# Convolution taps of a Mamba layer moved from VectorE to ScalarE and GpSimd, one core of Trainium2

## The chip, the cores and the metric

The kernel runs on one core of one Trainium2 chip. The metric is the device time of one launch in microseconds (us), the median of three runs. Below, an engine is named as the profile names it: PE is TensorE (PEld its weight loads), DVE is VectorE, ACT is ScalarE, POOL is GpSimd, SP is SyncE.

## What is computed

A graph convolution is followed by a Mamba layer, both with a residual, on 8192 tokens of 256 features. Cut to what matters here:

```python
x = x + adj @ (layernorm(x) @ gnn_weight) + gnn_bias        # adj is 8192 x 8192
h = layernorm(x) @ W_fc1.T + b_fc1
u, z = split(h @ W_in.T)                                    # 1024 channels each
u = sum(u_pad[:, k:k + L] * conv_w[:, k] for k in range(4)) + conv_b   # four taps in time
u = silu(u)
dt, B, C = split(u @ W_xproj.T)
delta = softplus(dt @ W_dt.T + b_dt)
h_t = exp(delta_t * A) * h_(t-1) + (delta_t * u_t) * B_t    # scan, 16 states a channel
y = (sum over states of h_t * C_t + u * D) * silu(z)
x = x + (y @ W_out.T) @ W_fc2.T + b_fc2
```

## The kernel before, in words

A first stage normalises the tokens, multiplies them by `gnn_weight` and writes the result (`support`) to HBM; the products of the linear layers around the Mamba layer are folded into `wc` (input side), `wo` (output side) and the bias column `bcin`. Then the tokens are taken in 32 **chunks** of 256, features on the partitions, time along the free dimension. One pass over a chunk has 64 **slots**: 8 tiles of 128 channels by 8 pairs of states. Every engine has the same program written out by hand, slot by slot, for two chunks, in a loop over the 16 pairs of chunks. In one pass three chunks are in work: the scan of a chunk, the preparation of the following one (`pieces`, `softplus`, `read_bc`: normalisation, u, z, convolution, Silu, delta, B and C), and the product with `adj` (`gnn`) for the one after that.

What each engine does for the scan, with the waits that order it:
- POOL makes the scan's input for two slots at once (`product`, L452), three items of two slots ahead, then adds the carried state to its first column (`carry_in`, L463). A product waits until the scan four items earlier has read its buffer (`BX_RING` = 4).
- ACT makes the decay factors three slots ahead (`exps`, L597), two instructions a slot, into one of four PSUM banks. In an odd slot it waits there until DVE has finished the pair of slots before (`st_done`).
- DVE scans a pair of slots (L850), multiplies by C (L860) and copies the last state (L862); every eighth slot adds the skip (L867) and gates (L875).
- PE sums over the states by transposes (`sums`, L1070), turns the result back (`turn_back`, L1079) and fills the rest with products of `adj` (L1054). How many of these stand in each slot is fixed at build time by `gnn_schedule`, from `tensor_work` and `vector_work`, which give an assumed work of PE and DVE in each slot.

The preparation sits in fixed slots, named by constants. The change touches these: for each of the four groups g of two channel tiles, PE multiplies u (L1128, slot `AT_U` + 4g) and z (`AT_Z` + 4g) into two PSUM banks. ACT copies u with its bias into `uraw` (L632), which has three columns of history in front, and writes the first tap into the bank (L638). DVE adds the other three taps, six instructions a group (L910): the last two write `u`. PE's next group of u waits for the semaphore `u_conv` of these. After the fourth group, in slot `AT_SILU` = 34, ACT loads a table, does Silu on z (L652) and u (L654), and loads the first table again (L655). PE's product with `W_xproj` (L1136) starts in slot `AT_XP` = 39, and `xd`, its split in three bf16 parts and softplus follow (`AT_XD`, `AT_SPLIT`, `AT_DT`). POOL copies the last three columns of `uraw` to its front for the next chunk (L432, slot `AT_SILU` + 3).

## Time and profile before

| | |
|---|---|
| median of 3 runs | 4822.18 us (4822.15 to 4822.63) |
| the profiled execution, its own time | 4825.73 us |
| its span, first to last instruction | 4823.5 us |
| DVE busy | 4420.1 us, 92% |
| PE busy | 4265.3 us, 88%; mean granted clock 0.941 |
| ACT busy | 3170.8 us, 66% |
| POOL busy | 3011.3 us, 62% |
| DMA | 120 GB/s over the span |

The shares of busy time are means over the first stage, the 32 passes and the last output. Busy PE is not PE at its peak, since matmuls overlap. A pass is followed best from one DVE instruction that occurs once in it to the next: the multiplication that ends the normalisation (`xc<-xc,m`, L896, slot 16).

### The profile page before, as it was taken

Reading aid. Unit: us, or ns where it says so; the run is one execution under the profiler, and the core shown is the slowest. Engines: PE = TensorE matmul, PEld = TensorE weight load, DVE = VectorE, ACT = ScalarE, POOL = GpSimd, SP = SyncE. Lnnn points to the kernel's source line nnn. Section 1 sums busy time; section 2 is a strip of 40 time slices with the busy share of each in tenths; the row PEclk is TensorE's granted clock in tenths of the full one; section 3 lists DMA queues with packets and bytes.
Section 4 is the critical chain, followed back from the end, with each engine's and each line's share of the span. In section 5 each row is a group of like instructions: output and inputs, shape, how many; then the busy total and the mean of one; then the engine's idle time right before and its main releaser. Section 6 shows DMA issues by size and latency. Waiting matters only on the chain.

```text
span 4823.5 us, 79085 instructions
## 1 busy us (share of the span) xinstructions
PE 4265.3 (88%) x22912; PEld 3583.8 (74%) x22912; DVE 4420.1 (92%) x5009; ACT 3170.8 (66%) x7216; POOL 3011.3 (62%) x2794
## 2 busy tenths in 40 slices
PE   7989999898989989988989989898989989898864
PEld 6877777777777777777777777777777777777754
DVE  5059999999999999999999999999999999999998
ACT  2057766666776666677666667766676766767773
POOL 0046666666666666666666666666666666667665
PEclk9999999999999999999999999999999999999977
DMA  6444433333434334333333343433433433334300
GB/s 229 162 148 127 131 123 119 119 123 128 127 120 132 114 119 132 120 126 125 127 118 123 123 126 125 128 117 117 126 129 124 132 121 114 126 124 127 99 1 5
DMA packets 311047, 585.42 MB, mean 121 GB/s; under 512 B 34736, under 2 KB 34992, under 8 KB 309968
## 3 DMA queue, kind: packets, MB, share of 16 engines
q1 hardware_dynamic: 310480, 578.99, 37.1%
q8 instruction: 218, 3.57, 0.3%
q14 instruction: 349, 2.86, 0.2%
HBM read 562.08 MB, written 16.78 MB: 120 GB/s over the span
## 4 chain that ended last, share of the span: by engine, by line
PE 40%; DVE 25%; issue 18%; ACT 13%; POOL 1%; DMA 1%; DVEq 1%; ACTq 0%; SPq 0%; POOLq 0%
DVE hx L850 15%; PE g L1054 14%; PE y L1070 9%; PE m L1128 5%; ACT hx L597 5%; PE m L1089 4%; DVE m L910 3%; ACT bc L723 2%; DVE state L862 2%; PE m L1136 2%; PE m L1165 1%; PE m L1150 1%; ACT u L654 1%; DVE u L910 1%; DVE y L867 1%
## 5 line engine op out<-in xcount | busy, mean ns | idle before, releaser
L452 POOL TENSOR_TENSOR bx<-du,bc 128x1024 f32<-128x1024 f32 x1024 | 2420.6, 2364 | 1347.3 <-DVE hx L850 1120.5
L597 ACT ACTIVATE hx<-delta,a_neg 128x256 f32<-128x256 f32 x4096 | 1747.8, 466 | 1080.8 <-DVE state L862 1052.6
L850 DVE TENSOR_TENSOR_SCAN hx<-hx,bx 128x1024 f32<-128x1024 f32 x1024 | 2344.1, 2289 | 51.8 <-issue 26.8
L1054 PE MATMUL g<-adj_sb,sup_sb 128*128 128x256 f32 x8192 | 2044.2, 395 | 1.2 <-DVE x1n L840 1.0
L1054 PEld LDWEIGHTS g<-adj_sb,sup_sb 128*128 128x128 f32 x8192 | 1561.4, 201 | 195.4 <-DMA sup_sb<-support 2.4
L860 DVE TENSOR_TENSOR pr<-hx,bc 128x1024 f32<-128x1024 f32 x1024 | 1253.3, 1224 | 50.9 <-DVE hx L850 18.8
L1070 PE MATMUL y<-ident,pr 128*128 128x128 f32 x8192 | 1122.4, 282 | 42.2 <-DVE y L875 41.4
L1070 PEld LDWEIGHTS y<-ident,pr 128*128 128x128 f32 x8192 | 994.6, 146 | 163.5 <-issue 78.4
L1128 PE MATMUL m<-xc,wc 128*128 128x256 f32 x2048 | 500.0, 387 | 104.4 <-DVE u L910 92.5
L1128 PEld LDWEIGHTS m<-xc,wc 128*128 128x128 f32 x2048 | 376.2, 191 | 196.0 <-DVE u L910 129.4
L1165 PE MATMUL m<-xs,pick 96*128 96x256 bf16 x1024 | 187.3, 299 | 113.9 <-ACT bc L723 71.4
L723 ACT ACTIVATE bc<-m 128x512 f32<-128x512 f32 x512 | 275.8, 593 | 18.2 <-PE m L1165 16.1
L1079 PE MATMUL y<-ident,yt 128*128 128x128 f32 x512 | 112.8, 305 | 186.9 <-ACT yt L730 186.9
L730 ACT ACTIVATE yt<-y 128x256 f32<-128x256 f32 x256 | 97.1, 379 | 262.5 <-PE y L1070 262.2
L1089 PE MATMUL m<-y,wo 128*128 128x256 f32 x1024 | 245.1, 383 | 3.1 <-DVE y L875 2.6
L1079 PEld LDWEIGHTS y<-ident,yt 128*128 128x128 f32 x512 | 68.0, 151 | 234.8 <-ACT yt L730 219.6
L1165 PEld LDWEIGHTS m<-xs,pick 96*128 96x128 bf16 x1024 | 91.4, 104 | 202.2 <-ACT bc L723 125.3
L910 DVE SCALAR_TENSOR_TENSOR m<-uraw,cols,m 128x256 f32<-128x256 f32 x512 | 217.0, 480 | 17.3 <-ACT m L638 17.3
L1089 PEld LDWEIGHTS m<-y,wo 128*128 128x128 f32 x1024 | 187.0, 191 | 30.9 <-issue 6.5
L463 POOL TENSOR_TENSOR bx<-bx,ex 128x4 f32<-128x4 f32 x1024 | 208.9, 204 | 0.0
L486 POOL TENSOR_TENSOR delta<-delta,spl 128x512 f32<-128x512 f32 x128 | 163.0, 1274 | 32.2 <-DVE delta L924 29.9
L867 DVE SCALAR_TENSOR_TENSOR y<-u,cols,y 128x256 f32<-128x256 f32 x256 | 123.6, 483 | 59.0 <-PE y L1079 58.4
(94 smaller groups left out, 3096.5 us busy)
## 6 DMA issues: line engine op xcount, KB each, us to landing
adj_sb<-adj_g SPq DMA_DIRECT2D x1024, 256.0 KB, 2.7
sup_sb<-support SPq DMA_DIRECT2D x1024, 256.0 KB, 3.1
delta<-x_tok SPq DMA_DIRECT2D x16, 512.0 KB, 3.9
support<-y SPq DMA_DIRECT2D x16, 512.0 KB, 2.9
xin<-x_fm SPq DMA_DIRECT2D x32, 256.0 KB, 2.7
out<-ob SPq DMA_DIRECT2D x32, 256.0 KB, 2.0
bc<-w_in_t SPq DMA_DIRECT2D x2, 2048.0 KB, 11.8
bx<-w_out SPq DMA_DIRECT2D x2, 1024.0 KB, 10.1
```

The lines of the kernel that those rows point to most:

```text
L452: pool.tensor_tensor(bx[:, j % BX_RING, :].rearrange("p (a t) -> p a t", t=T), v, bc[:, 0, ITEM * q:ITEM * q + ITEM, :].rearrange("p n (a ...
L463: pool.tensor_tensor(head, head, ex0[:, d, 2 * ITEM * q:2 * ITEM * (q + 1)], ALU.add).then_inc(bx_done, 1)
L597: ins = act.activation(h_bank[i % EX_RING][:, a * T:(a + 1) * T], delta[:, d, :], ACT.Exp, scale=a_neg[:, n:n + 1])
L723: act.activation(bc[:, w, np_, :], m_bank[(G_BC + w) % 2][:, :], ACT.Copy).then_inc(bc_done, 1)
L850: dve.tensor_tensor_scan(hs, hs, bx[:, r, o:o + SG * 2 * T], 0.0, ALU.mult, ALU.add).then_inc(scan_done, 1)
L860: dve.tensor_tensor(pr[:, r:r + SG, :], hx[:, b:b + SG, :], bc[:, 1, np_:np_ + SG, :], ALU.mult).then_inc(pr_done, 1)
L910: dve.scalar_tensor_tensor(acc if j < TAPS - 1 else u[:, h, e, :], uraw[:, e, j:j + T], cols[:, w:w + 1], acc, ALU.mult, ALU.add).then_inc ...
L1054: ins = pe.matmul(g_bank[:, f * T:(f + 1) * T], sup_sb[:, r % RING, kt % KL * F + f * P:kt % KL * F + (f + 1) * P], adj_sb[:, r % RING, kt ...
L1070: ins = pe.matmul(y_bank[:, b * P:(b + 1) * P], pr[:, i % PR_RING, a * T + b * P:a * T + (b + 1) * P], ident[:, :], start=(np_ == 0 and a ...
L1089: ins = pe.matmul(m_bank[G_O % 2][:, f * T:(f + 1) * T], wo[:, d, f * P:(f + 1) * P], y2[:, d, :], start=(d == 0), stop=(d == E - 1))
L1128: ins = pe.matmul(m_bank[base % 2][:, a * T:(a + 1) * T], wc[:, f, e * P:(e + 1) * P], xc[:, f, :], start=(f == 0), stop=(f == FH - 1))
L1165: ins = pe.matmul(m_bank[(G_BC + w) % 2][:, a * T:(a + 1) * T], pick[:, row:row + 1].to_broadcast([96, P]), xs[0:96, :], start=True, stop= ...
```

## The change

The convolution no longer runs on DVE. ACT reads the PSUM bank of u four times per channel tile and writes all four taps, each scaled by its weight: three into a new buffer `scaled` with three columns of history, the last into `u`. The bias goes through each tap in a table `tap_b`, which POOL makes once (two small instructions before the first pass). POOL then adds the three buffers, shifted by 0, 1 and 2 columns, to `u`, one instruction for two channel tiles. PE's next group of u waits for ACT (`u_raw`), and no longer for DVE. ACT's work on u is spread over two slots per group. The constants move: `AT_U` 18 to 17 (and `AT_Z` with it), `AT_SILU` 34 to 35, `AT_XP`, `AT_XD`, `AT_SPLIT` and `AT_DT` one slot later, with POOL's history copy. `vector_work` loses the term of the taps, so `gnn_schedule` gives other counts: of the 128 products of `adj` in a pass, 39 stand in slots 17 to 39 where 47 stood, and 8 more in the others.

```diff
--- before.py
+++ after.py
@@ -98,15 +98,15 @@
 AT_VAR = 14
 AT_RSTD = 15
 AT_XN = 16
-AT_U = 18
-AT_TAPS = AT_U + 2
+AT_U = 17
+AT_ADD = AT_U + 3
 AT_Z = AT_U + 2
 UZ_STEP = 4
-AT_SILU = AT_U + UZ_STEP * (E // 2)
-AT_XP = 39
-AT_XD = 44
-AT_SPLIT = 45
-AT_DT = 46
+AT_SILU = AT_U + UZ_STEP * (E // 2) + 2
+AT_XP = 40
+AT_XD = 45
+AT_SPLIT = 46
+AT_DT = 47
 AT_BC = 57
 BC_OVER = AT_BC + PAIRS - SLOTS
 AT_DT_LAST = BC_OVER
@@ -134,7 +134,7 @@
     w = 0.44 * len(sums_at(i)) + 0.25 * (i % PAIRS == AT_BACK)
     w += 1.72 * (AT_OUT <= i < AT_OUT + 4)
     w += 0.86 * (i in (AT_MEAN, AT_VAR))
-    w += 1.72 * (i in range(AT_U, AT_SILU, 2))
+    w += 1.72 * (i in range(AT_U, AT_U + 2 * E, 2))
     w += 0.86 * (AT_XP <= i < AT_XP + 4) + 0.86 * (i in range(AT_DT, AT_DT + 3 * (E // 2 - 1), 3) or i == AT_DT_LAST)
     w += 0.44 * (i >= AT_BC or i < BC_OVER)
     return w
@@ -145,7 +145,6 @@
     w = 1.85
     w += 0.8 * (i % PAIRS == AT_GATE) + 0.6 * (i == AT_STORE) + 0.8 * (i == AT_GREAD)
     w += 0.6 * (i in (AT_MEAN + 1, AT_XN))
-    w += 1.26 * (AT_TAPS <= i < AT_SILU and (i - AT_TAPS) % UZ_STEP < 2)
     w += 1.2 * (i - 3 in range(AT_DT, AT_DT + 3 * (E // 2 - 1), 3) or i - 3 - LAST_SLACK == AT_DT_LAST)
     return w
 
@@ -199,7 +198,7 @@
         z = sb("z", [P, 2, E, T])
         delta = sb("delta", [P, E, T])
         du = sb("du", [P, E, T])
-        uraw = sb("uraw", [P, E, HIST + T])
+        scaled = sb("scaled", [P, HIST, E, HIST + T])
         y2 = sb("y2", [P, E, T])
         xd = sb("xd", [P, T])
         xr1, xr2 = xc[:, 0, :], xc[:, 1, :]
@@ -217,6 +216,7 @@
         wxp = sb("wxp", [P, E, P])
         wdt = sb("wdt", [P, DI])
         cols = sb("cols", [P, C_ALL])
+        tap_b = sb("tap_b", [P, E, TAPS])
         a_neg = sb("a_neg", [P, E * NS])
         bcin = sb("bcin", [P, 2 * E])
         ident = sb("ident", [P, P])
@@ -280,7 +280,7 @@
         ln_xn = sem("ln_xn")
         held = sem("held")
         u_raw = sem("u_raw")
-        u_tap = sem("u_tap")
+        tap_b_set = sem("tap_b_set")
         u_conv = sem("u_conv")
         u_hist = sem("u_hist")
         z_raw = sem("z_raw")
@@ -418,7 +418,7 @@
             pool.memset(big[:, :], BIG).then_inc(consts_set, 1)
             pool.memset(ones[:, :], 1.0 / F).then_inc(consts_set, 1)
             pool.memset(state[:, :, :], 0.0).then_inc(st_zero, 1)
-            pool.memset(uraw[:, :, 0:HIST], 0.0).then_inc(st_zero, 1)
+            pool.memset(scaled[:, :, :, 0:HIST], 0.0).then_inc(st_zero, 1)
 
             pool.wait_ge(consts_set, 4)
             pool.wait_ge(w_small, SP_SMALL)
@@ -466,9 +466,20 @@
 
                 if i == AT_SILU + 3:
 
-                    pool.wait_ge(u_conv, count(s, h, 3 * E, 3 * E))
-                    tail, head = uraw[:, :, T:T + HIST], uraw[:, :, 0:HIST]
+                    pool.wait_ge(u_conv, count(s, h, HIST * E // 2, HIST * E // 2))
+                    both = scaled[:, :, :, :].rearrange("p j e t -> p (j e) t")
+                    tail, head = both[:, :, T:T + HIST], both[:, :, 0:HIST]
                     copy(head, tail).then_inc(u_hist, 1)
+                for g in range(E // 2):
+                    j = i - AT_ADD - UZ_STEP * g
+                    if 0 <= j < HIST:
+
+                        if j == 0:
+                            pool.wait_ge(u_raw, count(s, h, E, 2 * g + 2))
+                        else:
+                            pool.wait_ge(u_conv, count(s, h, HIST * E // 2, HIST * g + j))
+                        uu = u[:, h, 2 * g:2 * g + 2, :]
+                        pool.tensor_tensor(uu, uu, scaled[:, j, 2 * g:2 * g + 2, j:j + T], ALU.add).then_inc(u_conv, 1)
                 if i in (AT_SPLIT + 2, AT_SPLIT + 5):
                     was, rest = (xd[:, :], xr1) if i == AT_SPLIT + 2 else (xr1, xr2)
                     pool.wait_ge(split, count(s, h, SPLITS, i - AT_SPLIT))
@@ -519,6 +530,11 @@
                 chunk(s, 0)
                 chunk(s, 1, following)
 
+            pool.wait_ge(fold_out, FOLDS)
+            taps = cols[:, C_CONVW:C_CONVW + E * TAPS].rearrange("p (e j) -> p e j", j=TAPS)
+            pool.tensor_tensor(tap_b[:, :, :], taps, bcin[:, 0:E].unsqueeze(2).to_broadcast([P, E, TAPS]), ALU.mult).then_inc(tap_b_set, 1)
+            pool.wait_ge(tap_b_set, 1)
+            pool.tensor_tensor(tap_b[:, :, TAPS - 1], tap_b[:, :, TAPS - 1], cols[:, C_CONVB:C_CONVB + E], ALU.add).then_inc(tap_b_set, 1)
             for i in range(SLOTS):
                 pieces(0, 0, i)
             start_tile(0, 0, 0)
@@ -621,24 +637,23 @@
                     act.wait_ge(ln_log, count(s, h, 1, 1))
                     act.activation(rstd, rstd, ACT.Exp, scale=-0.5).then_inc(ln_rstd, 1)
                 for g in range(E // 2):
-                    if i == AT_U + UZ_STEP * g + 1:
-                        act.wait_ge(p_mm, count(s, h, GROUPS, G_U + 2 * g + 1))
-                        if g == 0 and isinstance(s, int) and s == 0 and h == 0:
-                            act.wait_ge(st_zero, 2)
-                        elif g == 0:
-                            act.wait_ge(u_hist, count(s, h, 1, 0))
-                        for a in range(2):
+                    for a in range(2):
+
+                        if i == AT_U + UZ_STEP * g + 1 + a:
+                            if a == 0:
+                                act.wait_ge(p_mm, count(s, h, GROUPS, G_U + 2 * g + 1))
+                                if g == 0 and isinstance(s, int) and s == 0 and h == 0:
+                                    act.wait_ge(st_zero, 2)
+                                    act.wait_ge(tap_b_set, 2)
+                                elif g == 0:
+                                    act.wait_ge(u_hist, count(s, h, 1, 0))
                             e = 2 * g + a
-                            act.activation(uraw[:, e, HIST:HIST + T], m_bank[G_U % 2][:, a * T:(a + 1) * T], ACT.Identity,
-                                           bias=bcin[:, e:e + 1]).then_inc(u_raw, 1)
-                        act.wait_ge(u_raw, count(s, h, E, 2 * g + 2))
-
-                        for a in range(2):
-                            e = 2 * g + a
-                            ins = act.activation(m_bank[G_U % 2][:, a * T:(a + 1) * T], uraw[:, e, 0:T], ACT.Identity,
-                                                 scale=cols[:, C_CONVW + e * TAPS:C_CONVW + e * TAPS + 1],
-                                                 bias=cols[:, C_CONVB + e:C_CONVB + e + 1])
-                            ins.then_inc(u_tap, 1)
+                            for j in range(TAPS):
+                                to = u[:, h, e, :] if j == TAPS - 1 else scaled[:, j, e, HIST:HIST + T]
+                                n = C_CONVW + e * TAPS + j
+                                ins = act.activation(to, m_bank[G_U % 2][:, a * T:(a + 1) * T], ACT.Identity,
+                                                     scale=cols[:, n:n + 1], bias=tap_b[:, e, j:j + 1])
+                            ins.then_inc(u_raw, 1)
                     if i == AT_Z + UZ_STEP * g + 1:
                         act.wait_ge(p_mm, count(s, h, GROUPS, G_Z + 2 * g + 1))
                         for a in range(2):
@@ -650,7 +665,7 @@
                     uu = u[:, h, :, :].rearrange("p a t -> p (a t)")
                     zz = z[:, h, :, :].rearrange("p a t -> p (a t)")
                     act.activation(zz, zz, ACT.Silu).then_inc(silu_done, 1)
-                    act.wait_ge(u_conv, count(s, h, 3 * E, 3 * E))
+                    act.wait_ge(u_conv, count(s, h, HIST * E // 2, HIST * E // 2))
                     act.activation(uu, uu, ACT.Silu).then_inc(silu_done, 1)
                     act.preload_act_table_set("natural_log_exp_and_others")
                 if i == AT_XD:
@@ -894,21 +909,6 @@
                     dve.wait_ge(ln_rstd, count(s, h, 1, 1))
                     r = rstd.unsqueeze(1).to_broadcast([P, FH, T])
                     dve.tensor_tensor(xc[:, :, :], xc[:, :, :], r, ALU.mult).then_inc(ln_xn, 1)
-                for g in range(E // 2):
-
-
-                    first = AT_TAPS + UZ_STEP * g
-                    if i == first:
-                        dve.wait_ge(u_tap, count(s, h, E, 2 * g + 2))
-                    if i in (first, first + 1):
-                        for n in range(3 * (i - first), 3 * (i - first) + 3):
-                            j, e = 1 + n // 2, 2 * g + n % 2
-                            if n >= 2:
-                                dve.wait_ge(u_conv, count(s, h, 3 * E, 6 * g + n - 1))
-                            w = C_CONVW + e * TAPS + j
-                            acc = m_bank[G_U % 2][:, n % 2 * T:n % 2 * T + T]
-                            dve.scalar_tensor_tensor(acc if j < TAPS - 1 else u[:, h, e, :], uraw[:, e, j:j + T], cols[:, w:w + 1],
-                                                     acc, ALU.mult, ALU.add).then_inc(u_conv, 1)
 
             def correct(s, h, g):
 
@@ -1119,7 +1119,7 @@
                             if off == 0 and g == 0:
                                 pe.wait_ge(ln_xn, count(s, h, 1, 1))
                             elif off == 0:
-                                pe.wait_ge(u_conv, count(s, h, 3 * E, 6 * g))
+                                pe.wait_ge(u_raw, count(s, h, E, 2 * g))
                             elif g > 0:
                                 pe.wait_ge(z_raw, count(s, h, E, 2 * g))
                             for a in range(2):
```

How the instructions now stand. On ACT, from the last group of u to the first exponentials after Silu (`hx<-delta,a_neg` are the exponentials, two a slot; `yt<-y` copies a summed tile for PE to turn back). Before:

```order
L597 ACTIVATE hx<-delta,a_neg 128x256 x4
L632 ACTIVATE uraw<-m,bcin 128x256 x2
L638 ACTIVATE m<-uraw,cols 128x256 x2
L597 ACTIVATE hx<-delta,a_neg 128x256 x4
L646 ACTIVATE z<-m,bcin 128x256 x2
L597 ACTIVATE hx<-delta,a_neg 128x256 x2
L652 ACT_TABLE_LOAD
L652 ACTIVATE z<-z 128x2048
L654 ACTIVATE u<-u 128x2048
L655 ACT_TABLE_LOAD
L730 ACTIVATE yt<-y 128x256
L597 ACTIVATE hx<-delta,a_neg 128x256 x16
```

Now, from the second tile of the last group of u:

```order
L654 ACTIVATE scaled<-m,tap_b,cols 128x256 x3
L654 ACTIVATE u<-m,tap_b,cols 128x256
L613 ACTIVATE hx<-delta,a_neg 128x256 x2
L661 ACTIVATE z<-m,bcin 128x256 x2
L613 ACTIVATE hx<-delta,a_neg 128x256 x4
L745 ACTIVATE yt<-y 128x256
L613 ACTIVATE hx<-delta,a_neg 128x256 x2
L667 ACT_TABLE_LOAD
L667 ACTIVATE z<-z 128x2048
L669 ACTIVATE u<-u 128x2048
L670 ACT_TABLE_LOAD
L613 ACTIVATE hx<-delta,a_neg 128x256 x14
```

Silu used to stand behind the second slot of a pair (slot 34, after the exponentials of slot 37); it stands now between the two slots of a pair (slot 35, between the exponentials of slots 38 and 39), and behind the copy `yt`.

On POOL, in slots 20 to 27 (`bx<-du,bc` are the products for the scan, `bx<-bx,ex` the carried state, `ex<-ex,state` the start of a channel tile). Before:

```order
L452 TENSOR_TENSOR bx<-du,bc 128x1024
L463 TENSOR_TENSOR bx<-bx,ex 128x4
L439 TENSOR_TENSOR ex<-ex,state 128x16
L452 TENSOR_TENSOR bx<-du,bc 128x1024
L463 TENSOR_TENSOR bx<-bx,ex 128x4
```

Now:

```order
L452 TENSOR_TENSOR bx<-du,bc 128x1024
L463 TENSOR_TENSOR bx<-bx,ex 128x4
L482 TENSOR_TENSOR u<-u,scaled 128x512 x2
L452 TENSOR_TENSOR bx<-du,bc 128x1024
L463 TENSOR_TENSOR bx<-bx,ex 128x4
L482 TENSOR_TENSOR u<-u,scaled 128x512
L452 TENSOR_TENSOR bx<-du,bc 128x1024
L463 TENSOR_TENSOR bx<-bx,ex 128x4
L482 TENSOR_TENSOR u<-u,scaled 128x512 x2
L439 TENSOR_TENSOR ex<-ex,state 128x16
```

Three additions stand between the products of every four slots; the first of them waits for ACT, and every product behind it on POOL waits with it.

## Rows read from the trace of the kernel before

**Rows 1.** Windows: busy us (and instructions) of PE, PEld, DVE, ACT, POOL, then clock and DMA.

```profile
345.52:4585.42 4239.90, 3828.59 (x20860) 3223.56 (x20859) 4077.97 (x4473) 2939.62 (x6690) 2822.57 (x2611) 0.95 0.38 123
...
2463.49:2607.96 144.47, 130.50 (x698) 110.12 (x696) 136.10 (x151) 98.10 (x223) 94.11 (x88) 0.93 0.38 122
...
2607.96:2656.48 48.52, 40.66 (x217) 34.69 (x216) 47.61 (x64) 34.31 (x72) 27.13 (x25) 0.99 0.36 117
2656.48:2746.82 90.34, 84.79 (x482) 70.98 (x480) 88.25 (x88) 63.84 (x152) 66.97 (x63) 0.97 0.41 131
```

**Rows 2.** Timeline of DVE in one pass: start, duration, engine, line, operation, [wait].

```profile
2607.96 0.68 DVE L896 TENSOR_TENSOR xc<-xc,m 128x512 f32<-128x512 f32 x1
...
2645.57 1.65 DVE L910 SCALAR_TENSOR_TENSOR m<-uraw,cols,m 128x256 f32<-128x256 f32 x4
...
2647.92 2.29 DVE L850 TENSOR_TENSOR_SCAN hx<-hx,bx 128x1024 f32<-128x1024 f32 x1
...
2651.45 2.29 DVE L850 TENSOR_TENSOR_SCAN hx<-hx,bx 128x1024 f32<-128x1024 f32 x1
...
2655.45 0.49 DVE L867 SCALAR_TENSOR_TENSOR y<-u,cols,y 128x256 f32<-128x256 f32 x1 [0.38 <-PE y L1079]
...
2656.48 2.30 DVE L850 TENSOR_TENSOR_SCAN hx<-hx,bx 128x1024 f32<-128x1024 f32 x1
```

**Rows 3.** Timeline of ACT, the same pass, around Silu.

```profile
2648.10 1.28 ACT L652 ACT_TABLE_LOAD   x1
2649.40 1.91 ACT L652 ACTIVATE z<-z 128x2048 f32<-128x2048 f32 x1
2651.21 1.89 ACT L654 ACTIVATE u<-u 128x2048 f32<-128x2048 f32 x1
2653.12 1.28 ACT L655 ACT_TABLE_LOAD   x1
...
2654.70 3.25 ACT L597 ACTIVATE hx<-delta,a_neg 128x256 f32<-128x256 f32 x8
```

**Rows 4.** Groups by line and shape: busy us, mean ns of one, idle before.

```profile
L646 ACT ACTIVATE z<-m,bcin 128x256 f32<-128x256 f32 x256 | 104.7, 457 | 5.7 <-PE m L1128 5.7
...
L658 ACT ACTIVATE xd<-m 128x256 f32<-128x256 f32 x32 | 11.7, 366 | 4.7 <-PE m L1136 4.7
...
L486 POOL TENSOR_TENSOR delta<-delta,spl 128x512 f32<-128x512 f32 x128 | 163.0, 1274 | 32.2 <-DVE delta L924 29.9
...
L475 POOL TENSOR_TENSOR xc<-xd,xc 128x256 f32<-128x256 f32 x32 | 23.2, 726 | 59.7 <-ACT xc L670 59.7
...
L892 DVE TENSOR_TENSOR xc<-x1n,m 128x512 f32<-128x512 f32 x32 | 21.7, 677 | 9.4 <-PE m L1104 9.4
```

**Rows 5.** Timeline of POOL: a product in the window, then softplus of the same pass.

```profile
2640.87 2.37 POOL L452 TENSOR_TENSOR bx<-du,bc 128x1024 f32<-128x1024 f32 x1 [4.20 <-DVE hx L850]
...
2643.34 0.23 POOL L439 TENSOR_TENSOR ex<-ex,state 128x16 f32<-128x16 f32 x1
...
2682.41 1.28 POOL L486 TENSOR_TENSOR delta<-delta,spl 128x512 f32<-128x512 f32 x1
2683.76 1.27 POOL L489 TENSOR_TENSOR du<-delta,u 128x512 f32<-128x512 f32 x1
2684.99 2.36 POOL L452 TENSOR_TENSOR bx<-du,bc 128x1024 f32<-128x1024 f32 x1
```

**Rows 6.** Timeline of PE in the same pass.

```profile
2608.69 1.99 PE L1128 MATMUL m<-xc,wc 128*128 128x256 f32 x8 [0.43 <-DVE xc L896]
...
2613.77 4.05 PE L1054 MATMUL g<-adj_sb,sup_sb 128*128 128x256 f32 x18
...
2654.86 0.55 PE L1079 MATMUL y<-ident,yt 128*128 128x128 f32 x2 [4.68 <-ACT yt L730]
...
2662.01 1.03 PE L1136 MATMUL m<-u,wxp 128*128 128x256 f32 x4
```

**Rows 7.** Groups by line: DVE's skip additions and what they waited for.

```profile
L867 DVE SCALAR_TENSOR_TENSOR y<-u,cols,y 128x256 f32<-128x256 f32 x256 | 123.6, 483 | 59.0 <-PE y L1079 58.4
```

## The prediction

> **What bounds the kernel now.** I read the shares of busy time first, then windows of one pass, then the timelines of the four engines in that pass. From the multiplication that ends one normalisation (L896) in the first pass with a scan to the same one 30 passes later the trace counts 4239.9 us, so 141.3 us a pass, and VectorE is busy 96% of it [rows 1]. A pass falls in two parts. From L896 (slot 16) to the scan of slot 38, the first one behind Silu, are 48.52 us with VectorE busy in 47.6; this stretch has the same length in every pass. The rest of the pass takes 90.3 us with VectorE busy in 88.25 [rows 1]; passes with the loop's end in this rest are some 5 us longer (144.47 against 138.86 us). The convolution, Silu and all the moved steps that bear on a wait lie in the first part, so I count it on a clock that starts at L896, in us.
>
> **What VectorE loses.** The six tap instructions of a group hold VectorE from 2645.57 to the next scan at 2647.92: 2.35 us, four times a pass, 9.4 us [rows 2]. A pair of slots costs 3.53 us from scan to scan, and before the scan of slot 38 it waited 0.38 us for PE's transpose, which stood behind Silu's copy [rows 2]. Alone, VectorE would come to that scan at 48.5 - 9.4 - 0.4 = 38.7. All that follows asks what it waits for instead.
>
> **ScalarE.** It loses two copies and two taps a group and gains eight scaled evacuations. No row has one from PSUM to SBUF with a scale and a bias from SBUF. The same shape costs 366 ns with neither and 457 ns with one [rows 4], so 548 with both; consecutive instructions overlap by some 0.1 us (Silu of u starts 0.10 before that of z ends) [rows 3], which makes 0.46 each and 1.84 for the four of a slot. The ends are 0.36 (a second column costs nothing) and 0.55 (no overlap). Exponentials cost 0.82 a slot (eight in 3.25) [rows 3]. TensorE's first product of u comes 2.75 after L896 (start 0.73, 1.99 long) [rows 6]. From there ScalarE has 8 x 1.84 of taps, 16 slots of exponentials x 0.82, four pairs of z at 0.72 (0.457 less the overlap, twice) and two copies of 0.3 (what lies between the second table load and the exponentials): 31.3 us without a break, to 34.1. VectorE would be faster: the exponentials for slot 27 end at 16.1 where it could scan at 15.7, and those for slot 35 at 31.8 where it could at 31.2, so with the wait its scans fall back by 0.5 and 0.6. Slot 34 then ends at 35.4 (34.3 alone, plus 1.1).
>
> **Silu.** Before, it stood behind the second slot of a pair, with 7 us of scans, the output step and the taps ahead of VectorE's next need; so its 6.3 us cost 0.4. Now it stands between the exponentials of slots 38 and 39, and ScalarE may not begin those of 38 before VectorE has ended slot 34. From 35.4: the copy and one slot of exponentials to 36.6, the table and Silu of z (1.30 and 1.81) [rows 3] to 39.7. Silu of u also needs the last GpSimd addition.
>
> **GpSimd.** Per pass 12 additions of 128x512 appear. One over a whole row costs 1.27 us, and 1.35 to the next where that waits for it, 1.23 where not [rows 5]; two rows of 256 columns cost 2 x 0.73 = 1.46 [rows 4]. The new operand is two rows of 256 in a buffer of 259. I take 1.30, near the first, since the product L452 takes 2.36 for four rows of 256; the ends are 1.2 and 1.46. The first addition waits until ScalarE has done a whole group: 2.75 + 1.84 + 0.3 + 0.82 + 1.84 and 0.2 of waits = 7.75. Behind it GpSimd has no break: 12 additions (15.6 with their waits), 7 products with the carried state (2.47 each, 2640.87 to 2643.34) [rows 5] and two tile starts (0.4) end at 41.0. Its products stay in time: that of slot 36 is handed over at 34.4, VectorE asks at 35.4. VectorE's next tiles are then safe, as before GpSimd idled 4.2 us ahead of one product [rows 5].
>
> **The sum.** Silu of u starts at 41.0; 1.91 to the table, 1.30 with it [rows 3], 0.82 for slot 39 and a wait of 0.1 give the scan of slot 38 at 45.2. It was 48.5: 3.3 us gained. Of the 9.4 us taken from VectorE, 1.1 go back before slot 34 and about 5 in front of slot 38. Of 32 preparations 31 stand beside a scan (the first, with 4 groups of PE, ScalarE and VectorE in a row, loses as much as it gains): 31 x 3.3 = 102 us. The profiled execution took 4825.7 us by its own time (span 4823.5), 3.5 over the median of 4822.2; it becomes 4723, the median **4720**.
>
> A rule speaks against the place of the additions. An addition of 512 columns costs GpSimd 1274 ns, while a VectorE instruction of the same size takes 677 [rows 4]. The Trainium skill (GPSIMD Engine Reference, Engine selection) would leave elementwise additions to VectorE, GpSimd being about twice as slow with two inputs. The trace agrees, with a factor of 1.9. By the rule's factor an addition is 1.35 us, 12 x 0.05 later for Silu, which gives 4739 as an estimate from that page.
>
> **Costed at nothing.** TensorE: 8 products of `adj` (0.45 us each, 18 halves in 4.05) [rows 6] move from slots 17 to 39 to the others, 3.6 us. The rest has 5.5 us without PE [rows 1], and PE's product with `W_xproj` started 5.5 us after the scan of slot 38, behind a wait of 4.68 us on the copy that stood behind Silu [rows 6]; now it waits for Silu alone and can start a microsecond ahead of that scan. This covers the 3.6 us. PE's wait for u ends earlier, at ScalarE's tap instead of VectorE's. Softplus, the split and `xd` come one slot later: no work is added, a softplus group (3.3 us of ScalarE) now falls behind the second slot of a pair twice of three times, where it fell there once, which is the place with more time; B and C are read in the same slots. The history copy of 72 instead of 24 columns is behind the last addition, where GpSimd is idle again. SP issues the same DMAs; those of `adj` follow PE's counts with four loads in hand. If this cover is gone, the first rival is the price.
>
> **Rivals.**
> - *TensorE gives it back.* If PE does not come out of Silu earlier, its 3.6 us end up in VectorE's waits for transposes, now 58 us in the whole run [rows 7]. Half of it is 31 x 1.8 = 56 us, so 4776; all of it is 112 us, no change at 4825 to 4832. For it: PE is already busy 84.8 of 90.3 us [rows 1]. Against: the order above. Chance 0.15, a third of it with no change.
> - *ScalarE's taps cost 0.55.* The saturated stretch is 2.9 longer and Silu's start 2.5 later, past the additions: 46.4; with additions at 1.46 it is 47.6 and 4794. Chance 0.07.
> - *GpSimd sets the end, slower.* Each 0.1 us on an addition delays Silu, and with it the scan, by 1.2 us. From 1.30 + 3.3 / 12 = 1.58 us an addition the kernel is slower than before. A row shifted by one or two columns has no example in the trace; were it as dear as a product of 1024 columns (2.36) [rows 5], the scan would come at 57.9 and the time be 5011; halfway, at 1.97, it is 4870. For it: GpSimd has no slack in this stretch. Against: a fixed 1.27 for every 512-column row seen. Chance 0.11.
> - *Silu is hidden after all.* If additions were done before ScalarE needs them, the scan came at 43.9, 31 x 4.6 = 143 us, 4679; if nothing waited, at 38.7, 4518. Against: ScalarE's order fixes the first. Chance 0.05.
>
> **The numbers.** The forecast has 0.62, with a range of its own of 4690 to 4755 (scan of slot 38 between 44.3 and 46.3). Faster by over 0.2% (9.6 us, about what a measurement can tell) is 0.62 + 0.10 + 0.07 + 0.05 = 0.84, same 0.05, slower 0.11. From 4685 to 4812 the range holds all but the hidden Silu (0.04), no change and slower, 0.80.
>
> **What would show it.** Right: no tap on VectorE; evacuations of about 0.55 us; 12 additions of about 1.3 us a pass; a new idle time of some 5 us before one scan a pass, ended by ScalarE's exponentials; 45 us from the multiplication that ends the normalisation to that scan, and a rest still near 90. Wrong: a rest that grows (TensorE), additions beyond 1.5 us, or a stretch without that idle time.

## The result and the profile after

The changed kernel takes 4607.68 us (median of 4 runs, 4605.84 to 4612.08) against 4822.41 us for the kernel before (4822.15 to 4823.84): a ratio of 0.9555, 95% interval 0.9539 to 0.9572, so 214.7 us less. The forecast was 102 us less; the direction is right, the size is half of what came, and the time lies below the range.

Windows of the changed kernel: 30 passes from the first multiplication that ends a normalisation (now L911) to the 31st, then one pass in the two parts that the prediction uses (L911 to the scan of slot 38; the rest), then a rest that holds the loop's end. Columns as in [rows 1].

```profile
341.91:4375.06 4033.15, 3699.88 (x20855) 3108.38 (x20853) 3782.40 (x3752) 3141.10 (x7170) 3225.36 (x2971) 0.99 0.40 129
2493.43:2537.27 43.84, 42.22 (x239) 37.00 (x240) 38.35 (x39) 41.05 (x88) 39.65 (x35) 1.00 0.35 112
2537.27:2626.33 89.06, 80.31 (x459) 66.05 (x457) 87.66 (x89) 63.68 (x152) 67.77 (x66) 1.00 0.43 141
2401.76:2493.43 91.67, 80.45 (x459) 65.94 (x457) 87.80 (x89) 63.80 (x152) 67.80 (x66) 1.00 0.42 138
```

A pass is 4033.15 / 30 = 134.4 us; it was 141.3 [rows 1]. In this pass both parts are shorter: the stretch to slot 38 went from 48.5 to 43.8, and the rest, forecast as unchanged, from 90.3 to 89.1. PE's granted clock is 1.00 in the stretch and in both rests; in the pass before the change it was 0.99 in the stretch and 0.97 in the rest.

DVE around the stretch (answers to [rows 2]):

```profile
2493.43 0.68 DVE L911 TENSOR_TENSOR xc<-xc,m 128x512 f32<-128x512 f32 x1
...
2528.37 0.15 DVE L877 COPY state<-hx 128x4 f32<-128x4 f32 x1
...
2531.97 0.48 DVE L882 SCALAR_TENSOR_TENSOR y<-u,cols,y 128x256 f32<-128x256 f32 x1
...
2537.27 2.30 DVE L865 TENSOR_TENSOR_SCAN hx<-hx,bx 128x1024 f32<-128x1024 f32 x1 [4.36 <-ACT hx L613]
```

No tap is left on DVE, its skip addition no longer waits for PE, and a new idle time of 4.36 us stands before the scan of slot 38, ended by ACT's exponentials.

ACT, from the first evacuation to the exponentials behind Silu (answers to [rows 3]):

```profile
2496.27 1.48 ACT L654 ACTIVATE scaled<-m,tap_b,cols 128x256 f32<-128x256 f32 x3 [1.06 <-PE m L1128]
2497.63 0.57 ACT L654 ACTIVATE u<-m,tap_b,cols 128x256 f32<-128x256 f32 x1
2498.08 0.40 ACT L745 ACTIVATE yt<-y 128x256 f32<-128x256 f32 x1
...
2523.27 0.74 ACT L654 ACTIVATE u<-m,tap_b,cols 128x256 f32<-128x256 f32 x1
2523.72 1.05 ACT L613 ACTIVATE hx<-delta,a_neg 128x256 f32<-128x256 f32 x2
...
2528.55 0.88 ACT L613 ACTIVATE hx<-delta,a_neg 128x256 f32<-128x256 f32 x2 [1.16 <-DVE state L877]
...
2530.74 1.91 ACT L667 ACTIVATE z<-z 128x2048 f32<-128x2048 f32 x1
2533.05 1.91 ACT L669 ACTIVATE u<-u 128x2048 f32<-128x2048 f32 x1 [0.40 <-POOL u L482]
...
2536.28 2.47 ACT L613 ACTIVATE hx<-delta,a_neg 128x256 f32<-128x256 f32 x6
```

Silu of u starts 39.62 us after L911 and waited 0.40 us for GpSimd's last addition. The four evacuations of a slot hold ScalarE for 1.81 us, from the first start to the start of the next instruction (2496.27 to 2498.08).

POOL, the first additions of the pass and those of the last group, and the two kinds of 512-column addition by line (answers to [rows 4, 5]):

```profile
2501.17 2.53 POOL L482 TENSOR_TENSOR u<-u,scaled 128x512 f32<-128x512 f32 x2 [2.26 <-ACT u L654]
...
2526.79 2.35 POOL L482 TENSOR_TENSOR u<-u,scaled 128x512 f32<-128x512 f32 x2
...
2531.75 1.27 POOL L482 TENSOR_TENSOR u<-u,scaled 128x512 f32<-128x512 f32 x1
```
```profile
L482 POOL TENSOR_TENSOR u<-u,scaled 128x512 f32<-128x512 f32 x384 | 454.5, 1184 | 167.8 <-ACT u L654 157.4
...
L497 POOL TENSOR_TENSOR delta<-delta,spl 128x512 f32<-128x512 f32 x128 | 163.1, 1274 | 16.9 <-DVE delta L924 16.3
```

PE round Silu (answers to [rows 6]):

```profile
2526.16 3.19 PE L1054 MATMUL g<-adj_sb,sup_sb 128*128 128x256 f32 x14
2529.19 0.38 PE L1079 MATMUL y<-ident,yt 128*128 128x128 f32 x2
2529.41 4.05 PE L1054 MATMUL g<-adj_sb,sup_sb 128*128 128x256 f32 x18
...
2536.77 1.03 PE L1136 MATMUL m<-u,wxp 128*128 128x256 f32 x4
```

The product with `yt` (L1079), which waited 4.68 us before, waits for nothing, and the 18 halves of `adj` behind it take 4.05 us (each product of `adj` is two matmuls, here called halves). DVE's skip additions (answers to [rows 7], where 58.4 us went to this wait):

```profile
L882 DVE SCALAR_TENSOR_TENSOR y<-u,cols,y 128x256 f32<-128x256 f32 x256 | 123.1, 481 | 13.8 <-PE y L1079 13.8
```

**What is to be explained.** From the DVE timelines, the two parts of the 30 passes have these means (us); the last row is a pass's difference times the 31 passes that have a preparation beside a scan:

| kernel | median | stretch to slot 38 | rest | pass |
|---|---|---|---|---|
| before | 4822.4 | 48.51 | 92.82 | 141.33 |
| changed | 4607.7 | 43.83 | 90.61 | 134.44 |
| difference x 31 | 214.7 | 145 | 68 | 213 |

The stretch brought 1.4 us a pass more than the 3.3 forecast, the rest 2.2 us that were not forecast at all. For the rest there were three theories. **A**: the copy of the sums to `yt` for slot 35 now stands ahead of Silu, because Silu moved, and PE no longer waits behind it. **B**: the steps after Silu (the product with `W_xproj`, copies, split, softplus), one slot later, stand better. **C**: the new counts of `adj` products in each slot (no tap term in `vector_work`) do it.

### The profile page after: what moved, and what is told of

Its sections match the earlier page's. It is cut to its first block, busy times and chain, and to the rows that moved or that the text cites. A ratio compares the mean times of both kernels' runs of the same rounds, so it can differ in the third digit from the quotient of the medians.

```text
span 4607.3 us, 78557 instructions
## 1 busy us (share of the span) xinstructions
PE 4135.5 (90%) x22912; PEld 3468.1 (75%) x22912; DVE 4104.9 (89%) x4241; ACT 3385.9 (73%) x7728; POOL 3442.0 (75%) x3180
## 4 chain that ended last, share of the span: by engine, by line
issue 33%; DVE 23%; POOL 16%; ACT 16%; PE 10%; DMA 1%; DVEq 1%; ACTq 0%; POOLq 0%; SPq 0%
DVE hx L865 17%; POOL bx L452 8%; ACT hx L613 6%; POOL u L482 6%; PE g L1054 4%; DVE pr L875 2%; ACT bc L738 2%; PE y L1070 2%; ACT delta L701 1%; POOL bx L463 1%; ACT spa L708 1%; ACT spa L710 1%; DVE state L877 1%; ACT L670 1%; PE m L1089 1%
## 5 line engine op out<-in xcount | busy, mean ns | idle before, releaser
L613 ACT ACTIVATE hx<-delta,a_neg 128x256 f32<-128x256 f32 x4096 | 1784.3, 494 | 842.6 <-DVE state L877 809.9
L1054 PE MATMUL g<-adj_sb,sup_sb 128*128 128x256 f32 x8192 | 1981.0, 382 | 1.4 <-DVE x1n L855 1.0
L1054 PEld LDWEIGHTS g<-adj_sb,sup_sb 128*128 128x128 f32 x8192 | 1483.5, 192 | 175.1 <-issue 11.6
L1070 PE MATMUL y<-ident,pr 128*128 128x128 f32 x8192 | 1096.9, 280 | 143.9 <-DVE y L890 101.2
L1070 PEld LDWEIGHTS y<-ident,pr 128*128 128x128 f32 x8192 | 970.3, 145 | 272.6 <-issue 151.2
L482 POOL TENSOR_TENSOR u<-u,scaled 128x512 f32<-128x512 f32 x384 | 454.5, 1184 | 167.8 <-ACT u L654 157.4
L654 ACT ACTIVATE scaled<-m,tap_b,cols 128x256 f32<-128x256 f32 x768 | 395.5, 638 | 41.2 <-PE m L1128 41.2
L463 POOL TENSOR_TENSOR bx<-bx,ex 128x4 f32<-128x4 f32 x1024 | 209.9, 205 | 0.0
L1165 PEld LDWEIGHTS m<-xs,pick 96*128 96x128 bf16 x1024 | 78.4, 98 | 171.3 <-ACT bc L738 65.0
L1079 PE MATMUL y<-ident,yt 128*128 128x128 f32 x512 | 104.5, 286 | 81.4 <-ACT yt L745 81.3
L500 POOL TENSOR_TENSOR du<-delta,u 128x512 f32<-128x512 f32 x128 | 163.3, 1276 | 5.2
L654 ACT ACTIVATE u<-m,tap_b,cols 128x256 f32<-128x256 f32 x256 | 166.0, 648 | 0.0
```

What stands on the lines that cost most here:

```text
L482: pool.tensor_tensor(uu, uu, scaled[:, j, 2 * g:2 * g + 2, j:j + T], ALU.add).then_inc(u_conv, 1)
L613: ins = act.activation(h_bank[i % EX_RING][:, a * T:(a + 1) * T], delta[:, d, :], ACT.Exp, scale=a_neg[:, n:n + 1])
L654: ins = act.activation(to, m_bank[G_U % 2][:, a * T:(a + 1) * T], ACT.Identity, scale=cols[:, n:n + 1], bias=tap_b[:, e, j:j + 1])
L1054: ins = pe.matmul(g_bank[:, f * T:(f + 1) * T], sup_sb[:, r % RING, kt % KL * F + f * P:kt % KL * F + (f + 1) * P], adj_sb[:, r % RING, kt ...
L1070: ins = pe.matmul(y_bank[:, b * P:(b + 1) * P], pr[:, i % PR_RING, a * T + b * P:a * T + (b + 1) * P], ident[:, :], start=(np_ == 0 and a ...
L1165: ins = pe.matmul(m_bank[(G_BC + w) % 2][:, a * T:(a + 1) * T], pick[:, row:row + 1].to_broadcast([96, P]), xs[0:96, :], start=True, stop= ...
```

## Experiments

Each was measured beside the kernel before, which had medians of 4824.1, 4826.1 and 4824.5 us in the three sessions. The means of stretch and rest are worked out as above; "the stretch" ends at the scan of slot 38. In the edits, `...` marks lines left out.

**1. The copy behind Silu again** (changed kernel; theory A undone).

```diff
-                    if i % PAIRS == AT_EVAC:
+                    if i % PAIRS == AT_EVAC and not (following and i == AT_SILU):
...
                         pieces(s + h, 1 - h, i)
+                        if i == AT_SILU:
+                            move_yt(s, h, i // PAIRS - 1)
```

> The changed kernel with one move on ScalarE: the copy yt of slot 35, on which TensorE waits, is put behind Silu again, as before the change. Theory A (the rest of a pass got 2.2 us shorter because TensorE is no longer held behind Silu, so its clock does not fall): TensorE waits 4 to 5 us on the copy in each pass, the mean granted clock falls from 0.99 to 0.95 to 0.97, the stretch to the scan of slot 38 grows from 43.8 to some 44.9 us and the rest from 90.6 to some 92.8; in all 4607.7 + 31 x 3.3 = about 4710 us. Theories B (the late steps, one slot later, shortened the rest) and C (the other counts of products of adj did): only the first stretch grows, rest 90.6 as now, about 4642 us.

Measured: 4700.55 us (ratio 0.9744, 0.9728 to 0.976), 93 over the changed kernel. Stretch 44.88, rest 92.43. PE and DVE round Silu in this kernel:

```profile
2432.10 3.19 PE L1056 MATMUL g<-adj_sb,sup_sb 128*128 128x256 f32 x14
2442.68 0.69 PE L1081 MATMUL y<-ident,yt 128*128 128x128 f32 x2 [7.39 <-ACT yt L745]
2443.16 6.69 PE L1056 MATMUL g<-adj_sb,sup_sb 128*128 128x256 f32 x18
```
```profile
2443.40 0.49 DVE L884 SCALAR_TENSOR_TENSOR y<-u,cols,y 128x256 f32<-128x256 f32 x1 [5.42 <-PE y L1081]
```

Windows of the 18 halves after that wait, and of the stretch and the rest:

```profile
2443.16:2449.68 6.52, 6.52 (x19) 5.25 (x19) 6.21 (x6) 3.49 (x9) 3.70 (x6) 0.59 0.26 83
2399.47:2444.27 44.80, 35.80 (x197) 31.00 (x198) 38.32 (x40) 41.75 (x90) 40.61 (x37) 0.93 0.26 83
2444.27:2538.80 94.53, 89.18 (x500) 74.28 (x499) 88.05 (x89) 62.80 (x150) 66.87 (x63) 0.98 0.46 147
```

PE stands idle for 7.39 us, and the same 18 halves that took 4.05 us take 6.69, at a mean granted clock of 0.59: it is 0.50, the lower of the two levels (1.2 GHz), up to 2448, and back at 1.00 (2.4 GHz) from 2449 on; over the rest it is 0.98. DVE waits 5.42 us for the transpose, which makes the stretch 1.05 longer. And PE comes out of the stretch with 197 matmuls instead of 239; the 42 others fall into the rest, where it is then busy 89.2 us. The copy's place is a cause, as theory A says, and its effect has two ends: one in each part. How much of it is the wait and how much the lower clock behind it, no run separates.

**2. Only the copy ahead of Silu** (kernel before). The edit is the mirror of the first: `move_yt` in slot 34, ahead of `pieces`.

> The kernel before with one move on ScalarE: the copy yt of slot 35 is done in slot 34 ahead of Silu. Nothing else is changed. Theory A: TensorE's wait of 4.68 us on it goes to under 1 us, the mean granted clock rises from 0.94 to 0.97 or more, VectorE's wait for the skip addition (58 us in the run) falls below 25 us, the stretch from L896 to the scan of slot 38 stays 48.1 to 48.5, the rest falls from 92.8 to some 90.6: about 4822 - 70 = 4750 us. Theories B and C: only the 0.4 us wait at the end of the stretch can go, 4810 to 4822 us.

Measured: 4795.06 us (0.9938, 0.9921 to 0.9954): 29 us gained, between what A (70 or so) and its rivals would give. The rest is 91.81, 1.0 shorter. The stretch stays at 48.56: DVE's wait for PE at its end gave way to one of 0.58 us for ScalarE's exponentials. So A is one part. Nor did all of PE's waiting for `yt` go. Its total in the run, with times and the longest, fell from 186.9 us in the kernel before to 127.0, and to 41.9 in run 5 below:

```profile
PE y L1081 <- ACT yt L730: 127.0, 60, 4.6
```
```profile
PE y L1081 <- ACT yt L730: 41.9, 42, 3.9
```

What is left here is a wait of 2.9 us in every pass, some 78 us after the normalisation, where another copy to `yt` stands on ScalarE behind a softplus group; in the pass looked at, PE's granted clock was 0.52 over the 5.7 us behind it.

**3. The late steps back** (changed kernel; theory B undone).

```diff
-AT_XP = 40
-AT_XD = 45
-AT_SPLIT = 46
-AT_DT = 47
+AT_XP = 39
+AT_XD = 44
+AT_SPLIT = 45
+AT_DT = 46
```

> The changed kernel with the product with W_xproj, xd, its split and softplus back in the slots that they had before the change (39, 44, 45, 46); Silu stays in slot 35. Theory B: the rest of a pass goes from 90.6 back to some 92.8, about 4676 us. Theories A and C: the small wait of VectorE on softplus (0.2 us a pass) comes back, 4607 to 4620 us.

Measured: 4646.54 us (0.9636, 0.962 to 0.9652), 39 more, between the two expectations. The stretch stays (43.85), the rest is 91.59, 1.0 longer, and in the passes without the loop's end 89.92 against 89.05. Some products of `adj` move with the steps, since `gnn_schedule` reads these constants. DVE at the first softplus group, in this kernel:

```profile
2304.15 2.29 DVE L865 TENSOR_TENSOR_SCAN hx<-hx,bx 128x1024 f32<-128x1024 f32 x1
...
2307.97 0.70 DVE L917 SCALAR_TENSOR_TENSOR m<-m,spa 128x512 f32<-128x512 f32 x1 [0.20 <-ACT m L712]
2308.70 0.69 DVE L924 SCALAR_TENSOR_TENSOR delta<-delta,m 128x512 f32<-128x512 f32 x1
2309.36 2.30 DVE L865 TENSOR_TENSOR_SCAN hx<-hx,bx 128x1024 f32<-128x1024 f32 x1
```

and in the changed kernel:

```profile
2290.97 2.29 DVE L865 TENSOR_TENSOR_SCAN hx<-hx,bx 128x1024 f32<-128x1024 f32 x1
2293.17 0.68 DVE L917 SCALAR_TENSOR_TENSOR m<-m,spa 128x512 f32<-128x512 f32 x1
2293.75 1.22 DVE L875 TENSOR_TENSOR pr<-hx,bc 128x1024 f32<-128x1024 f32 x1
...
2294.95 0.68 DVE L924 SCALAR_TENSOR_TENSOR delta<-delta,m 128x512 f32<-128x512 f32 x1
2295.54 2.29 DVE L865 TENSOR_TENSOR_SCAN hx<-hx,bx 128x1024 f32<-128x1024 f32 x1
```

The second of the group's two instructions (L924) needs the result of the first (L917). One slot later L917 falls between the scan and the product of a pair and L924 behind it: the pair takes 4.57 us from scan to scan. One slot earlier both stand behind the pair, DVE waits 0.20 for ACT, and L924 starts 0.73 behind L917: 5.21 us. The third group changes in the same way (4.58 against 4.86), the second in the other by less. That is B's 0.9 us. The wait of PE left over in run 2 is back here too, with 2.4 us: in the old slots ScalarE does the second softplus group ahead of that copy, in the new ones behind it.

**4. The tap term back in the counts** (changed kernel; theory C undone).

```diff
     w += 0.6 * (i in (AT_MEAN + 1, AT_XN))
+    w += 1.26 * (AT_U + 2 <= i < AT_U + 2 + 2 * E and (i - AT_U - 2) % UZ_STEP < 2)
```

> The changed kernel with the term of the taps left in the assumed work of VectorE, so that 8 more products of adj stand in the window of the convolution and 8 fewer in the rest, about as before the change. Theory C: the rest of a pass goes back to some 92.8 us, about 4676 us. Theories A and B: TensorE comes to the product with W_xproj 3 to 4 us later, which nothing waits for; 4600 to 4620 us.

Between the first product of u and the product with `W_xproj`, PE does 47 products of `adj` a pass in the kernel before, 39 in the changed one and, with the other slots of this kernel, 51 here: 12 more than in the changed kernel, not 8.

Measured: 4713.72 us (0.977, 0.9753 to 0.9786), 106 more, which neither side expected, and in the other part than C said: the rest stays (90.89), the stretch grows to 47.01. Its windows (stretch and rest of a pass), and ACT's waits for the product of u in this kernel and in the changed one (us in total, times, longest):

```profile
2270.67:2318.76 48.09, 47.35 (x257) 41.95 (x258) 38.69 (x40) 41.12 (x88) 40.73 (x37) 0.96 0.41 132
...
2407.99:2454.39 46.40, 45.67 (x257) 40.80 (x258) 38.51 (x39) 41.11 (x88) 40.71 (x37) 1.00 0.44 139
```
```profile
ACT scaled L655 <- PE m L1129: 119.1, 95, 3.0
```
```profile
ACT scaled L654 <- PE m L1128: 41.2, 36, 3.5
```

With 257 matmuls in the stretch PE is busy 47.35 of 48.09 us, and 45.67 of 46.40 in the next: the stretch is PE's, and the row of evacuations that ACT should do without a break waits for it. In a changed stretch of 43.8 us, of which PE is busy 42.2, there is no room for 12 more products; 8 more, at 0.45 us each, would make it 45.8 by an estimate from these numbers, which does not fit either. As an explanation of the rest C falls.

**5. A and B together, without the taps** (kernel before, experiment 2 and the four constants 40, 45, 46, 47).

> The kernel before, with its taps on VectorE, and two things of the change alone: the copy of the transposes of slot 35 ahead of Silu, and the products with W_xproj, the copies, the split and softplus one slot later. If the shorter rest of the pass in the changed kernel (2.2 us a pass) comes from PE's order alone, and has nothing to do with where the taps run, it appears here: the rest goes from 92.8 to about 90.7, and the time to 4822 - 31 x 2.1 = about 4757 us. If it needs the freed VectorE or the smaller number of adjacency products beside Silu (rival), it stays near the run with the copy alone: 4785 to 4800 us.

Measured: 4763.08 us (0.9872, 0.9855 to 0.9888). The rest is 90.77, as short as in the changed kernel (90.61), and each of the two steps brought 1.0. So 63 us, about as much as the rest gave in the changed kernel (68), can be had without moving a tap.

**6. The new counts alone** (kernel before, the tap term of `vector_work` left out).

> The kernel before, its taps on VectorE, with one thing of the change alone: the table that spreads the adjacency products no longer counts the taps as VectorE time, so fewer of these products stand beside the taps and more in the rest of the pass. In the changed kernel that was needed, since its shorter stretch would otherwise have been TensorE's. Here the stretch to the scan of slot 38 is VectorE's (47.5 of 48.5 us busy) and stays at 48.5, while the rest, where PE is busy 85 to 90 us of 90 to 96, gets more of them: the same or up to 1.5 us a pass longer, 4822 to 4870 us. If fewer products beside the taps were a gain by themselves (rival): 4750 to 4800 us.

Measured: 4816.48 us (0.9985, 0.9975 to 0.9994): 8 us or 0.15% less, below the 4822 to 4870 expected and far from the rival's 4750 to 4800. Here 34 products stand between u and `W_xproj`, 13 fewer than before. By themselves the counts gain next to nothing; they are what the shorter stretch needs.

**7. Silu one slot earlier** (changed kernel, `AT_SILU` 34).

> The changed kernel with Silu one slot earlier again (slot 34), everything else as changed. Silu of u cannot start earlier than now, since the last GpSimd addition ends at 39.6 us of the stretch, and one slot of exponentials more (0.82 us) stands behind the second table load, so the scan of slot 38 comes at 44.7 instead of 43.8. The copy of the transposes of slot 35 then stands behind Silu as in the kernel before, and PE waits there. If that wait alone is what lengthens the passes (theory A), the cost is that of the run which put the copy behind Silu (93 us) and 25 us more: about 4725 us. If the slot of Silu only counts through ScalarE's order (rival): 31 x 0.8 = 25 us, about 4633 us.

Measured: 4698.9 us (0.9736, 0.972 to 0.9752), stretch 44.93, rest 92.38: run 1 again. The 25 us more for ScalarE's order did not come: ahead of that scan DVE's skip addition waits 5.41 us for PE's late transpose in any case. What the change gained by moving Silu from slot 34 to 35 is that the copy gets ahead of it.

**8. Rows of 260 columns** (changed kernel, `scaled` one column wider, so that its rows are 260 instead of 259 columns apart).

```diff
-        scaled = sb("scaled", [P, HIST, E, HIST + T])
+        scaled = sb("scaled", [P, HIST, E, HIST + T + 1])
```

> The changed kernel with rows of 260 instead of 259 columns in the buffer of scaled copies, so that the two rows of an addition start at the same offset to four columns. In the changed kernel two of three kinds of addition take 1.26 us and one 1.09, in an order that repeats every other group. If the offset of the rows sets that, the pattern becomes the same in all four groups and the sum of a group's three changes; if not, the durations stay. GpSimd's last addition decides Silu of u by 0.40 us only (ScalarE's wait): shorter additions gain at most 31 x 0.4 = 12 us (4595 us), additions of 1.26 throughout cost at most 12 x 0.06 x 31 = 22 us (4630 us).

Measured: 4594.33 us (0.952, 0.9504 to 0.9536), 13 less. The three additions of every group now take 2.44 and 1.09 us, 3.53 together, where they took 3.62 and 3.60 in turn; the stretch is 43.46. The 0.37 us a pass are ScalarE's wait of 0.40 for the last addition, of which 0.07 is left.

**9. A 13th addition** (changed kernel, into a buffer nobody reads, behind the first of the last group).

> The changed kernel with a 13th GpSimd addition of the same size a pass, into a buffer that nobody reads, behind the first addition of the last group. In the changed kernel ScalarE waits 0.40 us for the last addition before Silu of u, so GpSimd has no slack there: the scan of slot 38 should come later by the whole addition, 1.1 to 1.3 us, at 45.0, and the time be 4608 + 31 x 1.2 = about 4645 us. If GpSimd had slack in this stretch (rival), the scan stays at 43.8 and the time at 4608.

Measured: 4636.01 us (0.961, 0.9594 to 0.9626), 28 more; the addition took 1.11 us, and the stretch is 44.78, 0.95 longer. GpSimd has no slack in the stretch: a later last addition delays the scan of slot 38 in full, and an earlier one, by the run before, brings it forward by up to the 0.40 us that ScalarE waited.

**10. The additions on VectorE** (changed kernel, the loop of the twelve additions moved from POOL's `pieces` to DVE's).

> The changed kernel with the twelve additions on VectorE instead of GpSimd, in the same slots; evacuations, Silu and everything else as changed. An addition of 512 columns costs VectorE 0.6 to 0.73 us from start to start, 7.2 to 8.8 a pass. VectorE would reach the scan of slot 38 at about 48 us; ScalarE can start Silu only behind slot 34 and the last addition, so that this scan comes at 48 to 51 us instead of 43.8: 4608 + 31 x (4.2 to 7.2) = 4740 to 4830 us. By the rule that elementwise additions belong on VectorE (Trainium skill, GPSIMD Engine Reference, Engine selection) it should be faster than the changed kernel: under 4600 us.

Measured: 5000.67 us (1.0368, 1.0351 to 1.0385), slower than the kernel before and far above the 4740 to 4830 expected; stretch 56.77. DVE's additions in this kernel and POOL's products beside them, and the group by line:

```profile
2554.43 1.74 DVE L911 TENSOR_TENSOR u<-u,scaled 128x512 f32<-128x512 f32 x1
...
2556.95 0.68 DVE L911 TENSOR_TENSOR u<-u,scaled 128x512 f32<-128x512 f32 x1
```
```profile
2553.27 2.35 POOL L452 TENSOR_TENSOR bx<-du,bc 128x1024 f32<-128x1024 f32 x1 [1.00 <-DVE hx L855]
...
2559.92 2.36 POOL L452 TENSOR_TENSOR bx<-du,bc 128x1024 f32<-128x1024 f32 x1 [3.69 <-DVE hx L855]
```
```profile
L911 DVE TENSOR_TENSOR u<-u,scaled 128x512 f32<-128x512 f32 x384 | 526.8, 1372 | 22.2 <-ACT u L644 19.8
```

Beside an idle POOL an addition takes 0.68 us. The one that starts at 2554.43 meets a product of POOL that runs to 2555.62, and ends 0.55 us behind it, after 1.74; eight of the twelve in every pass are long like this. The mean of 1372 ns is more than GpSimd's 1184. GpSimd is held up in turn: its small addition of the carried state (L463), 0.20 us elsewhere, takes 0.65 when it starts at 2555.58, before the long one has ended. The other instructions of DVE in the stretch read at least one of their tensors from PSUM and keep their times. The Trainium skill (SBUF — State Buffer, Who interferes with whom) calls the port pair that the two engines share an exclusive lock; this trace agrees.

**11. Silu one slot later still** (changed kernel, `AT_SILU` 36), behind the exponentials of slot 39.

> The changed kernel with Silu another slot later (slot 36), behind the exponentials of slot 39. The scan of slot 38 then needs nothing from behind Silu and comes about 39.6 us after the normalisation instead of 43.8; the scan of slot 40 waits, until the second table load and two slots of exponentials are done, about 45 us, where it now comes at 47.4. Gain 2.4 us a pass, 31 x 2.4 = 75 us: about 4533 us, with the idle time now before the scan of slot 40 (about 2 us). Rival: TensorE is the bound of this stretch (42.2 of 43.8 us busy) and gives part of it back as waits of VectorE on the transposes: 4560 to 4610 us.

Measured: 4530.01 us (0.939, 0.9374 to 0.9405), 78 less than the changed kernel. DVE and ACT in this kernel, with the normalisation at 2454.59:

```profile
2493.96 2.29 DVE L865 TENSOR_TENSOR_SCAN hx<-hx,bx 128x1024 f32<-128x1024 f32 x1
...
2499.49 2.30 DVE L865 TENSOR_TENSOR_SCAN hx<-hx,bx 128x1024 f32<-128x1024 f32 x1 [1.91 <-ACT hx L613]
```
```profile
2489.69 1.67 ACT L613 ACTIVATE hx<-delta,a_neg 128x256 f32<-128x256 f32 x4 [1.17 <-DVE state L877]
...
2494.49 1.90 ACT L669 ACTIVATE u<-u 128x2048 f32<-128x2048 f32 x1
...
2497.70 2.47 ACT L613 ACTIVATE hx<-delta,a_neg 128x256 f32<-128x256 f32 x6
```

The scan of slot 38 comes 39.37 us after L911 without a wait, the scan of slot 40 waits 1.91 us where slot 38 waited 4.36. Silu of u no longer waits for GpSimd. PE's granted clock is 1.00 in both parts of the pass, and the rival, that PE gives part of the gain back, did not come.

**12. Both, Silu in slot 36 and rows of 260.**

> Silu in slot 36 and rows of 260 columns together. In the run with Silu in slot 36 ScalarE does not wait for GpSimd before Silu of u any more; so the shorter additions have nothing to shorten: 4530 us, the same as with Silu in slot 36 alone. If additions still counted there (rival): another 12 us less, 4518.

Measured: 4527.13 us (0.9383, 0.9367 to 0.9399), 2.9 us less than run 11 and within its expectation of no change: where ScalarE does not wait for the additions, shorter ones gain nothing. These two are the fastest versions seen.

## Why the prediction was right in direction and half in size

The forecast fell 112.7 us short of the 214.7 measured. Two terms make this up: GpSimd's addition was priced too high (43 us, in the stretch), and the rest of the pass was put at no change (68 us).

- **VectorE loses 9.8 us, to 38.7: right.** In run 11, where nothing stands before it, the scan of slot 38 comes at 39.37, with 0.65 us of waits for exponentials.
- **ScalarE saturated, 1.84 us for the four evacuations of a slot: right.** Measured 1.81; the exponentials for slot 38 start at 35.1 (2528.55), forecast 35.4.
- **GpSimd, 1.30 an addition: too dear.** The mean is 1.184. Twelve times 0.116 is 1.4 us: the last addition ended at 39.6 instead of 41.0, and the scan came at 43.84 instead of 45.2. From Silu of u to the scan the forecast had 4.2 us, measured 4.22. The first addition was forecast to start at 7.75 and starts at 7.74 (2501.17), and GpSimd has no break behind it, as forecast. So this one term is the whole error in the stretch, 1.4 x 31 = 43 us. The scan came where the rival "Silu is hidden after all" put it if the additions are done in time (43.9), but Silu is not hidden: 4.36 us of wait stand before that scan.
- **The rival with dear additions has a wrong sum.** By the prediction's own terms a scan at 57.9 is 9.4 us later than the 48.5 before, 31 x 9.4 = 291 us, so 5113 us and not 5011; halfway, at 1.97 us an addition, it is 4969 and not 4870. The loss was added to the forecast instead of to the time before. The forecast itself is not touched by it.
- **The place of the additions.** Against the rule weighed in the prediction (Trainium skill, GPSIMD Engine Reference, Engine selection), VectorE was the worse place here: 1372 ns each beside POOL's products, 393 us more in all (run 10). The 677 ns [rows 4] belong to a subtraction with one operand in PSUM.
- **"Costed at nothing" is the step that failed.** It counted PE's earlier leave from Silu only as cover for 3.6 us of moved products, and the one slot for the late steps as no work. Both were gains: the rest became 2.2 us shorter, 68 us. PE's 4.68 us wait [rows 6] ended in a slow piece, the next row of the kernel before on PE:

```profile
2655.20 5.23 PE L1054 MATMUL g<-adj_sb,sup_sb 128*128 128x256 f32 x16
```

  So 16 halves took 5.23 us, where 18 take 4.05 now (PE's granted clock was 0.50 from 2656 to 2658 and 1.00 from 2659), and 23 more of the pass's matmuls fell into the rest (482 [rows 1] against 459), in which PE was busy 84.8 of 90.3 us. The copy ahead of Silu brings 1.0 a pass, the late steps' place another 1.0 (runs 2 and 5). Undone in the changed kernel, the two cost 1.8 and 1.0 in the rest (runs 1 and 3), more than the 2.2 together: there PE's wait is longer, 7.39 instead of 4.68 us.
- **The 8 moved products were no price but a condition.** With 12 more in the stretch it is 3.2 us longer (run 4); 8 alone were not run.
- **"TensorE gives it back"**, the rival for a loss, looked at the right engine with the wrong sign.
- 145 us from the stretch and 68 from the rest are 213 of the 214.7 measured.

## What to carry to other kernels

Where an engine works through a fixed order, a wait on it can cost more than its length: what it could not do there it does later, and in these runs PE did it at the lower clock at first. So when a change moves a long step (here Silu), look for the short one that now stands ahead of it or behind it, and count a wait that goes away as a gain in the part where its work lands. And take the price of an elementwise operation from a row with its operands in the same memories, beside the same neighbours.

## Not expected of the hardware

- After 7.39 us without work PE's granted clock was 0.59 on the mean over the next 6.5 us (0.50, then 1.00), and 18 halves took 6.69 us instead of 4.05 (run 1).
- A DVE addition with both inputs in SBUF takes 0.68 us beside an idle POOL and 1.74 when it starts under a running product there (run 10).
- GpSimd's addition of two rows of 256 takes 1.09 or 1.26 us, and the pattern changes when the rows are 260 instead of 259 columns apart (run 8). The cause is open.
- In the stretch that ScalarE fills without a break, its recorded durations grow while its pace stays: an evacuation lasts 0.57 at 2497.63 and 0.74 at 2523.27, and in both cases the next instruction starts 0.45 later. So the group's mean of 638 ns is not what one costs; the distance of the starts is.
